# The end of an attention layer: the last group's output finished in parts instead of whole

### What does this kernel compute?

```python
Wh = (h @ W).reshape(N, H, D)                       # N 4096, H 4, D 32
e = s_src[:, None, :] + s_dst[None, :, :]           # (N, N, H)
e = jnp.where(e >= 0, e, ALPHA * e)
e = jnp.where(adj[:, :, None] > 0, e, NEG_INF)
attention = softmax(e, axis=1)
h_prime = jnp.einsum('ijh,jhd->ihd', attention, Wh)
return jax.nn.elu(h_prime.reshape(N, H * D))        # added to x
```

### What does the change do?

The last group's tile `o` is treated as three parts. The first two heads (features 0 to 63, `EARLY`), whose values are complete after sweep 6, get their ELU and residual within sweep 7: the two ScalarE operations behind chunk 16, the two of VectorE behind chunks 20 and 23. The other two heads are finished by halves of 4 blocks: `finish(0)` reads the first four banks, adds up, divides; `finish(1)` does the same for the other four, while ScalarE works on the first half's ELU; then `elu_end` for each half. The output goes out in two transfers of 256 KB.

```diff
@@ constants @@
+        END = TAKEN + 4
+        EARLY = F // NP
+
+        def end_of(t, half):
+            return t[:, half * HALF:(half + 1) * HALF, EARLY:F]
@@ sync @@
-                sp.wait_ge(o_ready, NIG)
-                sp.dma_start(out_view[:, (NIG - 1) * GB:NIG * GB, :], o).then_inc(o_out, 16)
-                sp.wait_ge(o_out, 16 * NIG)
+                sp.wait_ge(early_out, 1)
+                for half in range(2):
+                    sp.wait_ge(o_ready, NIG + half)
+                    b = (NIG - 1) * GB + half * HALF
+                    sp.dma_start(out_view[:, b:b + HALF, :], o[:, half * HALF:(half + 1) * HALF, :]).then_inc(o_out, 16)
+                sp.wait_ge(o_out, 16 * (NIG + 1))
@@ scalar @@
+                def negative_exp_of(values, negative, n):
+                    nc.scalar.activation(negative, values, ACT.Relu, scale=-1.0).then_inc(neg_ready, 1)
+                    act.wait_ge(neg_ready, n)
+                    nc.scalar.activation(negative, negative, ACT.Exp, scale=-1.0).then_inc(neg_exp, 1)
...
                         if c == 16 and s % NP == 0 and s > 0:
                             negative_exp(s // NP - 1)
-                negative_exp(NIG - 1)
+                        if c == 16 and s == NSW - 1:
+                            act.wait_ge(summed, PARTS * (NSW - 1))
+                            negative_exp_of(o[:, :, 0:EARLY], neg[:, :, 0:EARLY], NIG)
+                for half in range(2):
+                    act.wait_ge(summed, PARTS * (NSW - 1) + END * (half + 1))
+                    negative_exp_of(end_of(o, half), end_of(neg, half), NIG + half + 1)
@@ vector @@
-                take(NSW - 1, 0)
-                take(NSW - 1, 1)
-                for n in range(4):
-                    add_up(NSW - 1, n)
-                elu(NIG - 1)
-                output(NIG - 1)
+                            if c == 20 and s == NSW - 1:
+                                vec.wait_ge(neg_exp, NIG)
+                                nc.vector.scalar_tensor_tensor(o[:, :, 0:EARLY], neg[:, :, 0:EARLY], -1.0, o[:, :, 0:EARLY],
+                                                               ALU.add, ALU.max).then_inc(elu_ready, 1)
+                            if c == 23 and s == NSW - 1:
+                                vec.wait_ge(elu_ready, NIG)
+                                nc.vector.tensor_tensor(o[:, :, 0:EARLY], o[:, :, 0:EARLY], blocks_of(xs, NIG - 1)[:, :, 0:EARLY],
+                                                        ALU.add).then_inc(early_out, 1)
+
+                def finish(half):
+                    g, a = NIG - 1, NP - 1
+                    b, r = g * GB + half * HALF, slice(half * HALF, (half + 1) * HALF)
+                    before = PARTS * (NSW - 1) + END * half
+                    take(NSW - 1, half, before)
+                    vec.wait_ge(summed, before + TAKEN)
+                    nc.vector.tensor_tensor(low[:, r], low[:, r], ratio[:, b:b + HALF, 2 * a:2 * a + 2].unsqueeze(3).to_broadcast(
+                        [P, HALF, 2, C1]), ALU.mult).then_inc(summed, 1)
+                    vec.wait_ge(summed, before + TAKEN + 1)
+                    nc.vector.tensor_tensor(bsum[:, r], bsum[:, r], low[:, r], ALU.add).then_inc(summed, 1)
+                    vec.wait_ge(summed, before + TAKEN + 2)
+                    nc.vector.reciprocal(inv[:, r], bsum[:, r, :, D]).then_inc(summed, 1)
+                    vec.wait_ge(summed, before + TAKEN + 3)
+                    nc.vector.tensor_tensor(end_of(o, half).rearrange("p b (k d) -> p b k d", k=2), bsum[:, r, :, 0:D],
+                                            inv[:, r].unsqueeze(3).to_broadcast([P, HALF, 2, D]), ALU.mult).then_inc(summed, 1)
+
+                def elu_end(half):
+                    b = (NIG - 1) * GB + half * HALF
+                    vec.wait_ge(neg_exp, NIG + half + 1)
+                    nc.vector.scalar_tensor_tensor(end_of(o, half), end_of(neg, half), -1.0, end_of(o, half), ALU.add, ALU.max
+                                                   ).then_inc(elu_ready, 1)
+                    vec.wait_ge(elu_ready, NIG + half + 1)
+                    nc.vector.tensor_tensor(end_of(o, half), end_of(o, half), xs[:, b:b + HALF, EARLY:F], ALU.add
+                                            ).then_inc(o_ready, 1)
+
+                finish(0)
+                finish(1)
+                elu_end(0)
+                elu_end(1)
```

More of the change, by code:

```diff
@@ L1052, in factored_attention @@
         neg_ready, neg_exp, o_ready, o_out = sem("neg_ready"), sem("neg_exp"), sem("o_ready2"), sem("o_out")
+        early_out = sem("early_out")
         MIXED = 15
@@ L1175, in steps @@
                                                  bias=dbig[:, c, 2 * a + k:2 * a + k + 1], scale=BIG).then_inc(step_ready, 1)
+                def negative_exp_of(values, negative, n):
+                    nc.scalar.activation(negative, values, ACT.Relu, scale=-1.0).then_inc(neg_ready, 1)
+                    act.wait_ge(neg_ready, n)
+                    nc.scalar.activation(negative, negative, ACT.Exp, scale=-1.0).then_inc(neg_exp, 1)
                 def negative_exp(g):
                     act.wait_ge(summed, PARTS * NP * (g + 1))
-                    nc.scalar.activation(neg, o, ACT.Relu, scale=-1.0).then_inc(neg_ready, 1)
-                    act.wait_ge(neg_ready, g + 1)
-                    nc.scalar.activation(neg, neg, ACT.Exp, scale=-1.0).then_inc(neg_exp, 1)
+                    negative_exp_of(o, neg, g + 1)
                 for n, t in enumerate(exps):
@@ L1323, in positive, with take @@
                                             ).then_inc(plus_ready, 1)
-                def take(s, half):
+                def take(s, half, before=None):
                     a, r = s % NP, slice(half * HALF, (half + 1) * HALF)
-                    before = PARTS * s + TAKEN * half
+                    if before is None:
+                        before = PARTS * s + TAKEN * half
                     vec.wait_ge(swept, GB * s + HALF * (half + 1))
```

### What did one profiled run look like?

The page is one execution under the profiler, slowest core; times in us unless marked ns, Lnnn a source line. Parts: engine busy times, 40 slices in busy tenths (PEclk is TensorE's granted clock), DMA queues, the critical chain, the costliest instruction groups (busy, mean ns, idle before and its releaser), DMA issues. The chain is left out here.

```text
span 1211.3 us, 25050 instructions
## 1 busy us (share of the span) xinstructions
PE 1117.7 (92%) x9291; PEld 726.1 (60%) x9291; DVE 1113.2 (92%) x1524; ACT 860.8 (71%) x1124; POOL 53.0 (4%) x51
## 2 busy tenths in 40 slices
PE   2899999999999999999999863999999999999994
PEld 0344444443444444344444451999999999999894
DVE  5899999998999998899999859999999999999995
ACT  3766666564666565466664256999999999999992
POOL 1960000000000000000000000000000000000000
PEclk9999999999999999999999997999999999999997
DMA  7754545353455454344530007112501430241000
GB/s 243 245 174 152 177 140 174 126 191 123 133 182 175 140 164 151 105 160 155 162 118 36 2 2 314 37 36 98 196 24 54 173 143 19 106 173 74 19 2 19
DMA packets 39182, 148.91 MB, mean 123 GB/s; under 512 B 8824, under 2 KB 13560, under 8 KB 32892
## 3 DMA queue, kind: packets, MB, share of 16 engines
q1 hardware_dynamic: 39040, 147.02, 35.4%
HBM read 111.22 MB, written 35.72 MB: 121 GB/s over the span
## 5 line engine op out<-in xcount | busy, mean ns | idle before, releaser
L1110 PE MATMUL psum<-vals,work 128*128 128x165 f16 x4096 | 420.9, 236 | 9.9 <-DVE bsum L1342 6.8
L745 DVE TENSOR_TENSOR acc<-psum,acc 128x1024 f32<-128x1024 f32 x256 | 312.9, 1222 | 23.6 <-PE psum L412 13.4
L1110 PEld LDWEIGHTS psum<-vals,work 128*128 128x128 f16 x4096 | 314.1, 97 | 15.8 <-issue 8.8
L412 PE MATMUL psum<-pick,hparts 128*128 128x512 f16 x1024 | 267.4, 384 | 0.1
L443 PE MATMUL psum<-rest_pick,hparts 128*128 128x512 f16 x1024 | 251.3, 379 | 4.4 <-DVE acc L754 4.4
L285 ACT CAST code<-psum 128x512 f16<-128x512 f32 x256 | 150.0, 586 | 147.3 <-PE psum L397 147.1
L293 ACT CAST rest_code<-psum 128x512 f16<-128x512 f32 x256 | 151.4, 592 | 125.7 <-PE psum L431 125.6
L1113 PE MATMUL psum<-work,mask 128*128 128x132 f16 x1024 | 209.1, 220 | 0.0
L1113 PE MATMUL psum<-acc,mask 128*128 128x132 f16 x1024 | 208.7, 219 | 0.0
L412 PEld LDWEIGHTS psum<-pick,hparts 128*128 128x128 f16 x1024 | 100.7, 99 | 124.4 <-issue 9.4
L443 PEld LDWEIGHTS psum<-rest_pick,hparts 128*128 128x128 f16 x1024 | 99.6, 98 | 120.1 <-issue 5.8
(11 more groups left out here) (147 smaller groups left out, 988.7 us busy)
## 6 DMA issues: line engine op xcount, KB each, us to landing
wh<-in_adj_t SPq DMA_DIRECT2D x128, 512.0 KB, 3.8
mask_t_dram<-mask_t SPq DMA_DIRECT2D x32, 1024.0 KB, 6.7
mask<-mask_t_dram SPq DMA_DIRECT2D x16, 2048.0 KB, 8.4
srow<-s_dram SPq DMA_DIRECT2D x4, 1024.0 KB, 5.4
wh<-s_dram SPq DMA_DIRECT2D x4, 1024.0 KB, 10.6
out_x<-acc SPq DMA_DIRECT2D x4, 512.0 KB, 3.2
last_row<-rest_code SPq DMA_DIRECT2D x64, 1.0 KB, 2.4
xs<-in_x SPq DMA_DIRECT2D x1, 256.0 KB, 3.0
```

The costliest lines, as they stand in the source:

```text
L412: last = nc.tensor.matmul(near_ps[s % 2][:, side * GW:(side + 1) * GW], hparts[:, WIN * window(u) + q, k, :], pick[half][r][:, q % 2, side ...
L745: nc.vector.tensor_tensor(acc_of(u), near_ps[s % 2], acc_of(u), ALU.max).then_inc(maxed, 1)
L1110: nc.tensor.matmul(banks[b][:, k * CH:(k + 1) * CH], m[:, k, b * P:(b + 1) * P], vals[:, c, 2 * a + k, :], start=(c == 0 and k == 0), stop ...
```

### What were the times without the change?

| what | value |
|---|---|
| time, median of 3 executions | 1214.99 us (1214.31 to 1217.72) |
| the profiled execution, its own time | 1212.85 us |
| its span in the trace | 1211.3 us |
| TensorE busy in the span | 1117.7 us (92%) |
| VectorE busy | 1113.2 us (92%) |
| ScalarE busy | 860.8 us (71%) |
| busy in 1170 to 1190 us, sweep 7: TensorE, VectorE, ScalarE | 20.00, 19.72, 17.14 us |
| TensorE's granted clock, 1170 to 1190 us, and mean | 1.00, 0.984 |

### What did the forecast say?

The prediction took the serial chain behind the last sweep as the bound: 2.3 us from the earlier last residual plus 0.7 us from the transfer, less 0.2 us in the sweeps, gives 2.8 us less, 1212.2 us, range 1210.8 to 1213.9.

### What happened to the run time?

About level: a run takes 0.24% less time than it did.

The changed kernel takes 1212.18 us (median of 22 executions, 1207.34 to 1214.40), the kernel before 1214.53 us (median of 22, 1212.72 to 1217.89). The ratio is 0.9976, with a 95% interval of 0.9967 to 0.9985: 2.9 us less, between 1.8 and 4.0. (The two medians lie 2.35 us apart.) The profiled execution took 1210.15 us with a span of 1208.5 us (before: 1212.85 and 1211.3).

What follows compares the result with a forecast made beforehand.

Steps and rivals of the forecast that it cites:

- the likeliest class: Whole kernel: a change within 0.3% (3.6 us), given chance 0.78, against 0.19 for faster and 0.03 for slower.
- The bound: Behind the last sweep: nothing runs in parallel; VectorE, ScalarE, VectorE, then one 512 KB transfer starting at 1204.24 us.
- Halving costs VectorE: Quotients behind the last sweep: halving an operation saves less than half, so VectorE finishes them 0.7 us later.
- Narrow work behind the last quotient: After the last quotient: ScalarE some 0.8 us, VectorE 0.9 us; last residual at about 1201.9 us, 2.3 us earlier.
- The transfers: Output at the end: the second transfer, half as large, takes 0.7 us less than the whole one's 3.2 us.
- What follows the landing: From the last transfer's landing to the span's end at 1211.3 us: taken as unchanged.
- The cost in the last sweep: Sweep 7 takes on about 1.1 us of ScalarE and 1.4 us of VectorE; 0.2 us was charged.
- The strongest way to the other side: Sweep 7's added work delays the ring by 2.5 us, the second transfer gains nothing; the kernel ends at 1215.2 us.

### Why was the prediction right?

The forecast was 1212.2 us, 2.8 us under the 1214.99 us then known for the kernel before, with a change within 0.3% as the likeliest class. The ratio of 0.9976 bears the class and the size out. That the median of 1212.18 us met the forecast to 0.02 us is luck: beside it the kernel before came to 1214.53 us, so the medians lie 2.35 us apart, while the ratio gives 2.9 us (1.8 to 4.0). The main cause of the outcome is the shorter chain behind the last sweep: 10.98 us from VectorE's first read of the banks to the last residual became 8.87 us, and the second, half as large transfer landed 2.3 us after its issue where the whole one took 3.2 us. Together that is 3.0 us up to the landing. The steps one by one, from six traces (one of the kernel before, two of the changed kernel, and one each of three kernels with a part of the change):

- **The bound.** The forecast took the end for one chain over VectorE, ScalarE and VectorE in which nothing runs in parallel. So it was: the last sweep was 53.2 us long in all six traces, and from the first read of the banks to the end of the span it took 18.07 us before, 16.80 us with the first two heads early alone, 16.65 us with halves and two transfers alone, and 15.47 us with the whole change. The times of the last three do not rank them; their intervals overlap.
- **Halving costs VectorE.** An operation on 256 elements took 0.42 us, on 512 0.69 and on 1024 1.22. The forecast had the last quotient 0.7 us later than before; it came 0.77 us later. The Trainium skill, "VectorE: DVE Perf Modes", section "The TRN2 errata — SBUF-src ops pay a fixed extra latency per instruction", gives (N + 151) / 0.96 ns for such an addition in fp32, measured there at 512 and 2048 elements. An estimate by it is 0.42, 0.69 and 1.22 us for the three widths; the trace agrees.
- **Narrow work behind the last quotient.** Forecast: 0.8 us of ScalarE and 0.9 us of VectorE. Measured: 0.87 and 0.88 us with the gaps between. The tail (from the first read of the banks to the end of the last residual) was forecast 2.3 us shorter and became 2.1 us shorter; the 0.2 us is the sum of such small parts (0.09 us in the quotients, 0.07 us in ScalarE, 0.06 us of gaps between the engines, less 0.02 us in VectorE's last two operations).
- **Which part brings it.** With the first two heads' ELU and residual moved into the last sweep alone, the tail was 9.07 us: 1.91 of the 2.11 us. With halves alone it was 9.84 us. On top of the early heads, halves bring only 0.20 us of the tail (9.07 to 8.87), because behind the last quotient they save 0.96 us (2.77 to 1.81) and ahead of it VectorE pays some 0.76 us (6.30 to 7.06). They also let the output leave in two transfers, which is worth more (0.9 us). Whether the first two heads' part of the output could be sent during the last sweep, without halves, was not tried.
- **The transfers.** Forecast 0.7 us off the 3.2 us of a whole transfer, because the second is half as large and the first, issued about 1 us before it, mostly out of its way. The landing became 0.9 us shorter (3.2 to 2.3), with 0.96 us between the issues, and putting the single transfer back into the changed kernel cost 0.88 us at the end of the span.
- **What follows the landing.** The forecast took it as unchanged; in the traces it was not. The span ends with a branch in TensorE's queue, which took 3.34 us in the one trace of the kernel before and 3.66 to 4.00 us in the five others. So the first pair of traces shows only 0.49 us less between the last residual and the span's end (7.09 to 6.60), and 2.60 us less from the first read to the end instead of 3.02. Without the branch, that out-phase is 3.75 to 3.79 us in the three traces with one transfer and 2.81 to 2.84 us in the three with two, 0.94 us apart. Whether the branch is shorter in the kernel before as a rule, or was so in that execution, is not shown.
- **The transfer by the page.** The Trainium skill, "SBUF — State Buffer", section "The DMA setup-cost knee", fits a transfer as 2 us plus bytes at 436 GB/s; an estimate by it is 3.2 us for 512 KB and 2.6 us for 256 KB, a saving of 0.6 us. The trace agrees on the first and not on the second: 2.3 us was measured, and that decides.
- **The cost in the last sweep.** Forecast 0.2 us, from 0.4 us that TensorE waited in the sweep before, which carries the full-width work. Measured 0.0: the two added operations of VectorE raised its busy time in the sweep by 1.03 us, and that came out of time in which it had waited for TensorE (3.01 us ahead of its first read of the banks became 2.26, and a wait of 0.24 us was gone). This term was mis-sized by its whole 0.2 us. The strongest way to the other side, that the added 2.5 us of ScalarE and VectorE delay TensorE, did not happen: in none of the four traces with the first two heads early did the sweep grow by more than 0.01 us.

So 2.3 + 0.7 - 0.2 = 2.8 us was forecast, and the traces show 2.1 + 0.9 - 0.0 = 3.0 us up to the landing; the errors of the terms are 0.2 us each and partly cancel. The mechanism was right in the terms that carry the gain, and wrong in the small one that was charged against it. The closing branch, which the forecast did not count, differs between traces by up to 0.66 us, more than any of these errors.

### What carries over to other kernels?

At the end of a kernel, first look for work whose inputs are ready a stage earlier, and put it where its engines already wait for another: that took 1.9 us off the tail here and did not lengthen the last sweep, in which VectorE had 3.0 us of waiting left ahead of its next read. Splitting the rest pays less than it seems when the split operations stand on the chain themselves, since an operation of half the width takes more than half the time (0.42 us at 256 elements, 0.69 at 512); add up the engine's chain at the new widths before counting on overlap (halves alone made VectorE's chain of quotients 0.77 us longer). The last transfer's size counts by itself: 256 KB landed 2.3 us after its issue where 512 KB took 3.2 us, although another 256 KB had been issued only 0.96 us before. And before two traces are compared at the end of a kernel, see what the span's last piece is: here it varied between 3.34 and 4.00 us, as much as the smaller terms of the sum.

### What did the runs show that was not expected?

The changed kernel's two traces differ by 4.42 us in when the end begins (1193.03 and 1197.45 us), far ahead of the change and more than the change is worth. Where it arises is read by following the same VectorE instruction through both traces. The second trace is behind by 1.55 us at 17 us (times of the first trace), by 1.81 us at 294 us, 3.22 us at 310 us, 3.21 us at 470 us and 4.62 us at 493 us. So nearly all of it arises in three places.

The first is GpSimd's idle time ahead of an early operation, in the first trace and in the second (total us, times, longest us; "issue" is time in which the engine waited for nothing that the profile shows):

```profile
POOL rank_w L611 <- issue: 9.6, 1, 9.6
POOL rank_w L611 <- issue: 11.1, 1, 11.1
```

The other two, near 299 and 483 us, lie in the first layer, where TensorE's granted clock fell in the second trace alone. From 299.0 to 302.4 us it was 1.00 in the first trace and 0.51 in the second. TensorE's windows from 480 to 520 us (busy and matmuls, mean granted clock, DMA share, GB/s) are, in the first trace:

```profile
480.00:520.00 40.00, 37.65 (x164) 0.96 0.34 104
```

and in the second:

```profile
480.00:520.00 40.00, 35.73 (x147) 0.91 0.28 93
```

Several times in this stretch TensorE waits some 2 us for VectorE, then runs eight matmuls. The timeline of the first trace has

```profile
479.80 1.90 PE L457 MATMUL psum<-over_pick,hparts 128*128 128x512 f16 x8 [2.04 <-DVE over_pick L695]
...
495.52 3.08 PE L457 MATMUL psum<-over_pick,hparts 128*128 128x512 f16 x8 [2.05 <-DVE over_pick L695]
```

and that of the second

```profile
483.01 3.29 PE L457 MATMUL psum<-over_pick,hparts 128*128 128x512 f16 x8 [2.04 <-DVE over_pick L695]
```

The 3.08 us at 495.52 are a fall of the clock too, which the second trace has as well, at 500 us. The one at 483 us it has alone: after the same wait of 2.04 us the eight matmuls took 1.90 us in one execution and 3.29 us in the other, where the granted clock from 480 to 485 us was 0.84 on average instead of 1.00, a mix of the two levels of 2.4 and 1.2 GHz. Whether the clock falls there differs between executions of one kernel. The two stretches with a fall that the first trace lacks give 1.41 us each, GpSimd's later start 1.5 us; together that is about the 4.42 us. Why either differs is not shown. Differences of this size between executions are why one execution of each kernel does not show 3 us in 1214.
